# Routed experts in pairs: tokens as the stationary operand, weights moving, inner products transposed on chip

**Profile.** The page is one execution under the profiler, slowest core; times in us unless marked ns, Lnnn a source line. Parts: engine busy times, 40 slices in busy tenths (PEclk is TensorE's granted clock), DMA queues, the critical chain, the costliest instruction groups (busy, mean ns, idle before and its releaser), DMA issues. The chain is left out here.

```text
span 4889.6 us, 95915 instructions
## 1 busy us (share of the span) xinstructions
PE 4262.9 (87%) x28432; PEld 2811.3 (57%) x28432; DVE 3343.4 (68%) x6644; ACT 2749.0 (56%) x4229; POOL 2101.7 (43%) x1241
## 2 busy tenths in 40 slices
PE   7754999999999999848879999988969999999798
PEld 3322555555555555535544444444437888888687
DVE  8766999999999999936568888888864444444000
ACT  2223888888888888624467777777753333332000
POOL 6546999999998999934410000000001001000121
PEclk9876999999999999978889999999989999999655
DMA  4443222122222222148731111111132111110452
GB/s 135 166 151 100 72 72 71 47 74 71 76 68 76 67 79 68 30 119 250 217 84 46 43 43 43 43 43 46 44 78 55 37 46 34 36 35 17 122 130 51
DMA packets 438969, 377.54 MB, mean 77 GB/s; under 512 B 229843, under 2 KB 341229, under 8 KB 438890
## 3 DMA queue, kind: packets, MB, share of 16 engines
q1 hardware_dynamic: 432202, 360.17, 26.4%
q0 software_dynamic: 6688, 16.41, 1.4%
HBM read 234.58 MB, written 142.34 MB: 77 GB/s over the span
## 5 line engine op out<-in xcount | busy, mean ns | idle before, releaser
L335 DVE CUSTOM_DVE_ANT_0 first_negated<-first_ps_scores,first_masks 128x1024 f32<-128x1024 f32 x768 | 923.3, 1221 | 181.1 <-PE first_ps_scores L248 162.1
L387 ACT ACTIVATE first_probs<-first_negated,first_row_min 128x1024 f32<-128x1024 f32 x768 | 866.0, 1156 | 223.5 <-DVE first_row_min L335 207.8
L260 PE MATMUL first_ps_probs_t<-first_ident,first_probs 128*128 128x128 f32 x6144 | 836.4, 278 | 108.9 <-DVE first_probs_t L344 57.4
L260 PEld LDWEIGHTS first_ps_probs_t<-first_ident,first_probs 128*128 128x128 f32 x6144 | 713.2, 142 | 331.6 <-ACT first_probs L387 120.3
L898 POOL TENSOR_TENSOR lepe_total<-lepe_total,lepe_product 96x1024 f32<-96x1024 f32 x360 | 865.5, 2404 | 2.2
L888 POOL TENSOR_TENSOR lepe_product<-lepe_image,lepe_weights 96x1024 f32<-96x1024 f32 x360 | 699.5, 1945 | 25.9
L335 DVE CUSTOM_DVE_ANT_0 second_negated<-second_ps_scores,second_masks 128x128 f32<-128x128 f32 (+7 forms) x768 | 568.0, 754 | 192.6 <-PE second_ps_scores L248 169.4
L387 ACT ACTIVATE second_probs<-second_negated,second_row_min 128x128 f32<-128x128 f32 (+7 forms) x768 | 590.9, 779 | 120.3 <-DVE second_row_min L335 106.5
L260 PE MATMUL second_ps_probs_t<-second_ident,second_probs 128*128 128x128 f32 x3456 | 523.4, 279 | 62.8 <-ACT second_probs L387 62.4
L248 PE MATMUL first_ps_scores<-first_keys,first_queries 96*128 96x512 bf16 x1536 | 466.7, 385 | 76.2 <-DMA first_keys<-split_k 62.0
L396 ACT COPY first_probs_t<-first_ps_probs_t 128x512 f32<-128x512 f32 x768 | 413.8, 590 | 175.2 <-PE first_ps_probs_t L260 171.6
(11 more groups left out here) (201 smaller groups left out, 6076.8 us busy)
## 6 DMA issues: line engine op xcount, KB each, us to landing
first_masks<-mask SPq DMA_DIRECT2D x96, 512.0 KB, 7.3
pf_w_in<-w_gate_up SPq DMA_DIRECT2D x32, 696.0 KB
split_k<-pa_parts SPq DMA_DIRECT2D x96, 192.0 KB
first_queries<-split_q SPq DMA_DIRECT2D x96, 192.0 KB, 2.6
first_keys<-split_k SPq DMA_DIRECT2D x96, 192.0 KB, 2.7
split_k<-pc_parts SPq DMA_DIRECT2D x96, 192.0 KB, 3.0
second_queries<-split_q SPq DMA_DIRECT2D x96, 192.0 KB
second_keys<-split_k SPq DMA_DIRECT2D x96, 192.0 KB
```

Of the source, the lines that this page charges most:

```text
L260: tr = nc.tensor.transpose(ps_probs_t[:, h % RING, (b - first) * P:(b - first + 1) * P], probs[:, i % 2, b * P:(b + 1) * P], ident[:, :])
L335: nc.vector.tensor_tensor_reduce(negated[:, i % 2, 0:wide], ps_scores[:, i % 2, 0:wide], added, -1.0, 3.0e38, ALU.add, ALU.min, row_min[:, ...
L387: nc.scalar.activation(probs[:, i % 2, 0:wide], negated[:, i % 2, 0:wide], ACT.Exp, bias=row_min[:, i % items:i % items + 1], scale=-1.0). ...
```

**Timings so far.**

| what | value |
|---|---|
| time, median of three | 4883.61 us |
| time of the profiled execution | 4891.35 us |
| its span | 4889.6 us |
| first weight load of the experts phase issued | about 4547 us |
| first gather issued | 4567.95 us |
| first scatter issued | 4594.94 us |
| last scatter issued | 4880.3 us |
| TensorE busy between 4590 and 4850 us | 260.0 us of 260 |
| granted TensorE clock in that stretch | 0.50 |
| moved between 4590 and 4620 us | 168 GB/s, DMA engines busy 62% |
| moved between 4750 and 4800 us | 116 GB/s, DMA engines busy 45% |
| scatter, issue to landing, min / median / max | 2.4 / 5.9 / 7.3 us |
| SyncE's wait for scatters, in front of index loads | 148.3 us in 22 waits |

**Reference program.**

```python
# E = 32 experts, CAP = 48 slots, H = 192, I = 464
xb = x[token_buf].reshape(E, CAP, H)                 # gathered tokens
gu = jnp.einsum('ech,ehf->ecf', xb, W_gate_up)       # (E, CAP, 2*I)
g, u = jnp.split(gu, 2, axis=-1)
inter = jax.nn.silu(g) * u
yb = jnp.einsum('eci,eih->ech', inter, W_down)
yb = yb * w_buf.reshape(E, CAP, 1)
routed = jnp.zeros((T, H), x.dtype).at[token_buf].add(yb.reshape(E * CAP, H))
```

**Patch.** Two experts (a pair) share one set of tiles: the first has partitions 0 to 47, the second 64 to 111. The transposed tokens are now the stationary operand and the weights move, 464 columns at a time, the two experts' matmuls alternating between the two halves of the output partitions. The inner products come out with tokens on partitions, so they are transposed on TensorE (four transposes a pair) and copied by ScalarE before the output projection, which runs two pairs behind the input projection. The indices are no longer stored and loaded: gather and scatter take them from the tile that VectorE made them in. The tile rows between the two experts are cleared once.

```diff
-    SLOTS = 8
-    AHEAD = 2
+    SLOTS = 8
+    PAIR_SLOTS = SLOTS // 2
     GROUPS = EXPERTS // SLOTS
-    BOTH = 2 * INNER_CHUNKS
+    SIDE_AT = P // 2
+    BOTH = SIDE_AT + CAPACITY
...
+        def rows_of(e, wide=False):
+            return slice(SIDE_AT * e, SIDE_AT if wide and e == 0 else SIDE_AT * e + CAPACITY)
...
 # SyncE
-                for n in range(AHEAD):
-                    load_weights(0, n, True)
-                sp.wait_ge(rows_made, 4)
-                sp.dma_start(slot_rows[:, :, :], row_at[:, :, :]).then_inc(rows_stored, 16)
-                sp.wait_ge(rows_stored, 16)
-                for n in range(SLOTS):
-                    load_index(0, n, True)
-                for n in range(AHEAD, SLOTS):
-                    load_weights(0, n, True)
+                for k in range(SLOTS):
+                    load_weights(0, k, True)
                 with sp.Fori(1, GROUPS) as g:
-                    for n in range(SLOTS):
-                        load_weights(g, n, False)
-                        load_index(g, n, False)
+                    for k in range(SLOTS):
+                        load_weights(g, k, False)
...
 # GpSimd
+                def gather(expert):
+                    n, at = expert // 2 % PAIR_SLOTS, rows_of(expert % 2)
+                    if expert >= SLOTS:
+                        pool.wait_ge(y_ready.sem, y_ready.after(0, expert - SLOTS))
+                    nc.gpsimd.indirect_dma_start(out=x[n][at, :], ...
+                                                 in_offset=bass.IndirectOffsetOnAxis(ap=row_at[:, expert, 0:1], axis=0)).then_inc(gathered[n], 16)
+                def scatter(expert):
+                    n, at = expert // 2 % PAIR_SLOTS, rows_of(expert % 2)
+                    pool.wait_ge(y_ready.sem, y_ready.after(0, expert))
+                    if expert:
+                        pool.wait_ge(scattered, scattered_after(0, expert - 1))
...
+                for expert in range(SLOTS):
+                    gather(expert)
+                for pair in range(EXPERTS // 2):
+                    if pair < EXPERTS // 2 - PAIR_SLOTS:
+                        for e in range(2):
+                            gather(2 * pair + SLOTS + e)
+                    for e in range(2):
+                        scatter(2 * pair + e)
...
 # TensorE, input projection
-                    for k in range(BOTH):
+                    for part in range(2):
                         for c in range(CHUNKS):
-                            mm = nc.tensor.matmul(ps_in[:, n % 2, k * CAPACITY:(k + 1) * CAPACITY], w_in[n][:, c, k * INNER_CHUNK:(k + 1) * INNER_CHUNK],
-                                                  x_t[n % 2][:, c, :], start=(c == 0), stop=(c == CHUNKS - 1))
+                            for e in range(2):
+                                at = rows_of(e, True)
+                                mm = nc.tensor.matmul(ps_in[at, n % 2, part, 0:INNER], x_t[n % 2][:, c, at], w_in[2 * n + e][:, c, part * INNER:(part + 1) * INNER],
+                                                      start=(c == 0), stop=(c == CHUNKS - 1))
...
+                def turn_inter(g, n):
+                    pe.wait_ge(inter_ready.sem, inter_ready.after(g, n))
+                    pe.wait_ge(inter_t_ready.sem, inter_t_ready.after(g, n - 1))
+                    for k in range(INNER_CHUNKS):
+                        tr = nc.tensor.transpose(ps_mid[:, k * BOTH:(k + 1) * BOTH], inter[:, n % 2, k * INNER_CHUNK:(k + 1) * INNER_CHUNK], ident[0:BOTH, 0:BOTH])
...
 # TensorE, output projection
                     for k in range(INNER_CHUNKS):
-                        mm = nc.tensor.matmul(ps_y[:, n % 2, 0:C], inter[:, n % 2, k * CAPACITY:(k + 1) * CAPACITY], w_out[n % SLOTS][:, k, :],
-                                              start=(k == 0), stop=(k == INNER_CHUNKS - 1))
+                        for e in range(2):
+                            at = rows_of(e)
+                            mm = nc.tensor.matmul(ps_y[at, n % 2, 0:C], inter_t[:, n % 2, k * BOTH + at.start:k * BOTH + at.stop], w_out[2 * slot + e][:, k, :],
+                                                  start=(k == 0), stop=(k == INNER_CHUNKS - 1))
...
 # TensorE, order of a group
-                        if not (first and n == 0):
-                            go_out(g, n - 1)
+                        if not (first and n < 1):
+                            turn_inter(g, n - 1)
+                        if not (first and n < 2):
+                            go_out(g, n - 2)
...
 # ScalarE
+                def copy_inter(g, n):
+                    act.wait_ge(inter_turned.sem, inter_turned.after(g, n))
+                    act.wait_ge(out_made.sem, out_made.after(g, n - 2))
+                    nc.scalar.copy(inter_t[:, n % 2, :], ps_mid[:, 0:INNER_CHUNKS * BOTH]).then_inc(inter_t_ready.sem, 1)
```

More of the change, by code:

```diff
@@ L2130, in experts_phase, with per_pair @@
         sem = phase_semaphores(nc, ctx, "pf")
-        def per_expert(label, steps=1):
-            return Progress(sem(label), [steps] * SLOTS)
+        def per_pair(label, items=1):
+            return Progress(sem(label), [1] * (items * PAIR_SLOTS))
         ident = sb("ident", [P, P])
@@ L2139, in experts_phase @@
         row_at = sb("row_at", [CAPACITY, EXPERTS, 2], I32)
-        index = [sb(f"index{n}", [CAPACITY, 2], I32) for n in range(SLOTS)]
         w_in = [sb(f"w_in{n}", [CHUNK, CHUNKS, 2 * INNER]) for n in range(SLOTS)]
         w_out = [sb(f"w_out{n}", [INNER_CHUNK, INNER_CHUNKS, C]) for n in range(SLOTS)]
-        x = [sb(f"x{n}", [CAPACITY, C + EXPERTS]) for n in range(SLOTS)]
-        x_t = [sb(f"x_t{n}", [CHUNK, CHUNKS, CAPACITY]) for n in range(2)]
-        silu = sb("silu", [INNER_CHUNK, 2, INNER_CHUNKS * CAPACITY])
@@ L2146, in experts_phase @@
[L2146 to L2153, removed]
+        x = [sb(f"x{n}", [BOTH, C + EXPERTS]) for n in range(PAIR_SLOTS)]
@@ new lines, in experts_phase @@
+        x_t = [sb(f"x_t{n}", [CHUNK, CHUNKS, BOTH]) for n in range(2)]
+        silu = sb("silu", [BOTH, 2, INNER])
+        inter = sb("inter", [BOTH, 2, INNER])
+        inter_t = sb("inter_t", [INNER_CHUNK, 2, INNER_CHUNKS * BOTH])
+        y = [sb(f"y{n}", [BOTH, C]) for n in range(PAIR_SLOTS)]
+        ps_x = ps("ps_x", [CHUNK, BANK])
+        ps_mid = ps("ps_mid", [INNER_CHUNK, BANK])
+        ps_in = ps("ps_in", [BOTH, 2, 2, BANK])
+        ps_y = ps("ps_y", [BOTH, 2, BANK])
+        ident_loaded, sums_loaded, rows_made = sem("ident_loaded"), sem("sums_loaded"), sem("rows_made")
@@ L2154, in experts_phase @@
+        x_cleared = sem("x_cleared")
         w_loaded = [sem(f"w_loaded{n}") for n in range(SLOTS)]
-        index_loaded = [sem(f"index_loaded{n}") for n in range(SLOTS)]
-        gathered = [sem(f"gathered{n}") for n in range(SLOTS)]
+        gathered = [sem(f"gathered{n}") for n in range(PAIR_SLOTS)]
         scattered = sem("scattered")
[L2158 to L2169, removed]
+        pe_turn = sem("pe_turn")
+        x_turned = per_pair("x_turned")
+        x_t_ready = per_pair("x_t_ready")
+        in_made = per_pair("in_made")
+        silu_ready = per_pair("silu_ready")
+        inter_ready = per_pair("inter_ready")
@@ L2171, in in_loop, with scattered_after @@
+        inter_turned = per_pair("inter_turned")
+        inter_t_ready = per_pair("inter_t_ready")
+        out_made = per_pair("out_made")
+        y_ready = per_pair("y_ready", 2)
+        def scattered_after(g, k):
+            return g * (16 * SLOTS) + 16 * (k + 1)
+        def rows_of(e, wide=False):
+            return slice(SIDE_AT * e, SIDE_AT if wide and e == 0 else SIDE_AT * e + CAPACITY)
         def in_loop(engine, group):
@@ L2182, in _, with load_weights @@
                 sp.dma_start(ident[:, :], d["ident"]).then_inc(ident_loaded, 16)
-                def load_weights(g, n, first):
-                    expert = bass.ds(g * SLOTS + n, 1)
+                def load_weights(g, k, first):
+                    expert = bass.ds(g * SLOTS + k, 1)
                     in_at = d["w_gate_up"][expert, :, :].rearrange("e (c p) f -> (e p) c f", p=CHUNK)
@@ L2188, in load_weights @@
                     if not first:
-                        sp.wait_ge(in_made.sem, in_made.after(g, n - SLOTS))
-                    sp.dma_start(w_in[n][:, :, :], in_at).then_inc(w_loaded[n], 16)
+                        sp.wait_ge(in_made.sem, in_made.after(g, k // 2 - PAIR_SLOTS))
+                    sp.dma_start(w_in[k][:, :, :], in_at).then_inc(w_loaded[k], 16)
                     if not first:
-                        sp.wait_ge(out_made.sem, out_made.after(g, n - SLOTS))
-                    sp.dma_start(w_out[n][:, :, :], out_at).then_inc(w_loaded[n], 16)
@@ L2208, in _ @@
-                sp.wait_ge(rows_stored, 16)
-                for n in range(SLOTS):
-                    load_index(0, n, True)
-                for n in range(AHEAD, SLOTS):
-                    load_weights(0, n, True)
```

(107 more changed lines are left out.)

8 lines of the change are left out of this document (4 added, 4 removed).

**Forecast.** With TensorE no longer bounding, serial scatters set the end: 4595 us plus 32 x 7.2 = 230, less about 15, gives 4810, plus 4 to close: span near 4814, 75 less than 4889.6. Predicted time 4808 us, between 4765 and 4850.

**After the run.** The kernel now needs 0.86% less time.

| what | before | after |
|---|---|---|
| time, median | 4878.84 us (4 runs) | 4842.51 us (4 runs, 4831.93 to 4847.48) |
| ratio to before | | 0.9914, 95% interval 0.9892 to 0.9936 |
| span of the profiled execution | 4889.6 us | 4845.9 us |
| experts phase, from its first DMA issue to the end of the span | 4548.5 to 4889.6: 341.1 us | 4551.8 to 4845.9: 294.1 us |
| first scatter, counted from the phase's start | 46.4 us | 57.2 us |

The change made the kernel faster by 0.86%. The phases ahead of the experts phase are the same code and still differ by some microseconds from one execution to the next (4536.3 to 4551.8 us over the profiles of this study), so the last phase's own length is the finer measure: it fell by 47.0 us. It is known from one profiled execution of each kernel.

What follows compares the result with a forecast made beforehand.

Steps and rivals of the forecast that it cites:

- TensorE leaves the critical path: Experts phase: TensorE, the bound before at 9.4 us an expert, no longer bounds after the operand swap.
- 6.5 us a pair if the two halves of the array overlap and 11.3 if not: TensorE, experts phase: time of a pair's matmuls and transposes with halves overlapping or one after the other, against 18.8 before.
- The price, 345 ns for 192 columns: TensorE matmuls, experts phase: 1.8 ns a column, applied to eight matmuls of 464 columns and eight of 192 a pair.
- its sign of the overlap: Attention matmuls of line 278 last 602 ns but are busy 121 each, since four column strips run together.
- Only two other chains would be left, the weights and the scatters, at 7.2 us an expert: Experts phase: weight loads at 6.8 us an expert end near 4765 us; serial scatters 7.2 us apart end near 4814.
- the forecast 15: End of the experts phase: about 15 us saved because the last few scatters land without weight traffic.
- the forecast 4595 us of the span: First scatter of the experts phase: stays near 4595 us, as before, needing the third pair's weights.
- The first scatter would stay where it was: Start of the experts phase: first scatter near 4595 us as before, though the output product runs two pairs late.
- Indices used where they are made add nothing: Experts phase: gathers 10 us sooner and no index waits on the weight queue lie ahead of the chains, adding nothing.
- The rival, scatters stretched to 9.5 us by the gathers queued with them: Experts phase: 32 scatters take 304 us, end near 4893; chances given only for within 0.3% (0.04) and slower (0.02).

**Why the kernel became faster by 0.86%, and where the forecast went wrong.**

The forecast was 4808 us, in a range of 4765 to 4850; measured were 4842.51 us, in the range and on the forecast side, but with 36 us of gain where some 75 were expected. In short: the change took TensorE off the critical path of the last phase, the one that computes the experts, and in its place came a loop that the forecast had not seen, from a result over the gathers that it releases back to the next result. It took 8.44 us an expert, where 9.4 were taken before and 7.2 forecast.

**TensorE leaves the critical path: right, in part by luck.** Before, an expert took 9.4 us of a TensorE that was busy without a gap. That this was the floor is shown by the run of the old kernel in which only the indices were taken from the tile where they are made: each expert still took 9.4 us. After the change TensorE is busy for 23.7 us of 50, about 8 us of a pair's 17. The forecast had 6.5 us a pair if the two halves of the array overlap and 11.3 if not, and the 8 lie between; but the count behind both was wrong. A float32 matmul leaves two records in these traces (16 input matmuls an expert in the old kernel, 32 records) and a transpose one. The price, 345 ns for 192 columns, was that of a record, and it was paid for eight matmuls of each product where there are sixteen records. By the same price (an estimate, linear in the columns) they take 13.3 and 5.5 us in a row, with the transposes more than 20 us a pair, above the 18.8 of two experts in the old kernel. So the overlap was not a bonus, as the forecast had it, but the condition of the gain. It came in full: with the output product one pair late, at the old granted clock of 0.50, the output product of a pair took 2.80 us, which one expert's had taken before, and the input product 6.43 us. The rest was given by the clock, which the forecast left at 0.50: after the change it was about 0.6 during the input products (5.5 us in the steady rounds) and 1.00 during the output products (1.5 us). The forecast read its sign of the overlap from attention matmuls that last 602 ns and are busy 121 ns each; that alone does not show it, since the old kernel's input matmuls, which use 116 columns each and no strips, also last 394 ns and are busy for 200. The Trainium skill, page "TensorEngine Tiling (Array Packing)", section "Theoretical Speedup", gives up to twofold for a dimension of at most 64; the trace agrees, with 16 records in the 2.80 us of 8.

**Only two other chains would be left, the weights and the scatters, at 7.2 us an expert: wrong, and the main miss.** A third chain was there, a loop, and it took 8.44 us an expert, 17.0 a pair. A result frees the token tile; the two gathers of the pair four further on are issued (1.2 us) and land (6.6 us); TensorE transposes them, then does the input product of the pair before theirs (5.5 us), which stands behind that wait in its program, and an output product (1.5 us); and only then comes the result that releases the next gathers. The token tiles have four pair slots, the output product runs two pairs late and the transposes one pair early, so no round of slack is left. Giving the tokens eight slots cut the last phase from 294.1 to 259.5 us, to 4802.49 us in all. Running the output product one pair late instead of two cut the phase to 252.1 us, to 4794.17 us in all. Leaving out every second scatter changed nothing in the 17 us of a pair (one execution), so the serial scatters were not the bound. To put the next pair's transposes behind the input product would be a third cure; no run tried it. With the loop gone, the forecast's rate is nearly met: 6.9 us an expert over the same 24 intervals with eight token slots, 7.0 with the output product one pair late, and then the weights (with eight token slots the input products are 13.8 us apart, at 164 GB/s) and the scatters are about equally close bounds.

Over the 24 intervals from the first scatter, 8.44 instead of 7.2 us made 30 us. The run-out paid 12 of them back: the last results come almost together and their scatters, with no weights in flight, follow at 3.6 us each, seven intervals in 25 us, where 7.2 us less the forecast 15 would have made 35; and the last scatter and the end took 9.3 us where the forecast had 11. The first scatter came 14 us after the forecast 4595 us of the span, 11 of them in the phase itself. Together that is the 32 us between the forecast span, 4814 us, and the measured one.

**The first scatter would stay where it was: wrong by 11 us.** It came 57.2 us after the phase's start instead of 46.4. The forecast named the cause, the third pair's weights, but did not work out when those land: at its own 6.8 us an expert six experts' weights take 41 us to issue, and the third input product started 46.7 us after the phase's start, with its 5.5 us, the transposes and the output product behind it. With the output product one pair late the first scatter comes after 43.7 us.

**Indices used where they are made add nothing: right for this kernel, by a wrong picture of the kernel before.** With the new products, sending the indices through memory again cost 2.8 us of the phase in one profile and nothing in the medians, since the start is set by weights. In the kernel before, the same part alone gives 17.2 us (4860.38 us, ratio 0.9958): there the start waited for tokens, and the first gather came 17 us sooner, not 10.

**The rival, scatters stretched to 9.5 us by the gathers queued with them: not borne out.** Within a pair they were 6.7 to 8.0 us apart, and 8.44 on average over all, by the loop. Its end near 4893 us does not follow from its own terms either: 4595 + 304 - 15 + 4 is 4888.

So the measured gain is this, in the last phase: TensorE's 9.4 us an expert gave way to 8.44 (23 us over 24 intervals), the run-out of results one by one gave way to one in quick succession (35 us over the last seven intervals), and the start came 11 us later. That makes 47 us in the profiled executions and 36 in the medians; that the difference lies in the phases before, which the change doesn't touch and which vary by some microseconds, is likely but not shown.

**What to carry to other kernels.**

When a change takes the bounding engine off the path, walk each ring of buffers once around before the sum is made: who frees the slot, how many rounds before the data is needed that happens, what stands behind the wait in the engine's own program, and whether the latency of the transfer then stands in series with the work. A stage that is made to run later (here the output product) takes slack from every ring that its result frees and moves the first result back (here by 13.5 us, one pair's weights, for one pair). And a part that gains 17 us by itself can be worth 3 or less behind another part: time both, apart and together. Last, count the records of one instruction in the program before a price per record is used: a slip by two in the count was hidden here by an overlap that gave two back.

**What the runs showed of the hardware.**

The granted clock was 0.50, TensorE's 1.2 GHz, from 4570 to 4850 us before the change, though its records cover all of the 260 us up to 4850, with weight tiles of 116 columns and 48 moving ones, or of 48 and 192. It was 0.95 in the 20 us up to 4550, and TensorE stood idle for the 20 us after that. After the change, with 464 moving columns and TensorE busy for less than half of the time, it was 0.70 on average, and 1.00 during the output products right behind a long input product. The Trainium skill, page "TensorE: Matmul & The Clock Gate", section "What's actually happening", has the busy array at 2.4 GHz and the idle one at 1.2; the rows before the change do not follow that, if busy is read from the records.

Scatters landed more slowly while weights were in flight: one of 48 rows took 2.4 to 2.9 us to land once the weights had ended, and 6.3 and 6.9 us under them, in the chain of waits of the same kernel (after the change). The Trainium skill, page "DMA: Bandwidth & Descriptors", section "Queues, rings and completion order", states that each DMA engine takes turns between its queues a whole packet at a time; no run here separates that from other causes, but the landing times fit it.
